# A four-layer graph network on one NeuronCore: two products of the 256-wide layer move to the pass ahead, state and output rows get rings of four, the last pass gathers three turns ahead

## The chip, the cores and the metric

The kernel runs on one core of a Trainium2 chip. The metric is the device time of one launch in microseconds, from the first to the last instruction, with a little around it. A core has a matrix engine (TensorE, PE in the profile; PEld is its weight load), a vector engine (VectorE, DVE), a scalar engine (ScalarE, ACT), a general engine (GpSimd, POOL) and a queue engine (SyncE, SP). Each runs its own list of instructions in order; semaphores are the only tie between lists. SP issues the plain transfers, POOL the indexed ones (gather and scatter); both kinds go through the core's 16 DMA engines.

## What is computed

100,000 nodes of 128 features go through four layers, each followed by a layer normalization. 25,000 edges, sorted by target `dst`, touch at most 25,000 target nodes.

```python
x = layernorm(x + L0(x, edge_attr))         # segment sum of attributes, softplus, two products
x = layernorm(x + L1(x, src, dst, weight))  # (x@Ws + mean_neigh(x)@Wn + b) / 2
x = layernorm(x + L2(x, src, dst))          # relu(x@w_s + segsum((x@w_n)[src]))
x = layernorm(x + L3(x, src, dst))          # two Chebyshev convolutions, K=3, 128 -> 256 -> 128

def cheb(x):                                # lap(h) = segsum(w * h[src], dst)
    t1 = lap(x); t2 = 2*lap(t1) - x
    return x@W[0] + t1@W[1] + t2@W[2] + b
L3 = lambda x: cheb(relu(cheb(x)))
```

With G02 = W[0]-W[2], Gm1 = W[1], G2x2 = 2 W[2] the first convolution is `x@G02 + lap(x)@Gm1 + lap(lap(x))@G2x2 + gb1`; V02 and V12 play the same part for the second.

## The kernel before, in words

A row that no edge ends in needs no neighbour, so the kernel does all layers of it in one pass over the nodes. The rows at the ends of edges go through passes over the edges, 49 turns ("quads") of four tiles of 128 edges. The passes, in order: `tgt0`, `src0`, `nodes`, `index`, then the six that this document is about:

- `L1`, `L2`: gather the source rows from `state1` or `state2`, sum them per target, two products, normalize, store the new state (`state2`, `state3`).
- `T1`: lap(x). Gather from `state3`, weigh, sum; store the sums by rows (`lap1`) and by columns (`lap1_cols`).
- `T2`: gather from `lap1`, weigh, sum; load the same turn's rows of `state3` and of `lap1_cols`; three products of 512 columns for each half of the 256 hidden columns, relu into `hT`; then the product with V02 (`near_out`) and the hidden rows themselves (`state_h`).
- `LH`: gather 256-wide rows of `state_h`, weigh, sum, products with V12; `most_out` = `near_out` + one half, `lap2` = the other.
- `LU`: gather from `lap2`, weigh, sum, add to `most_out`, normalize, and scatter the rows to the output with an indexed transfer (`out_dram`, L615).

A seam stands between passes: every engine drains and waits for all five (`enter`, `leave`), since a pass gathers what the one before stored.

One turn of a pass is spread over the engines. POOL issues four gathers into a slot of `rows`, a ring of four (`gather`, L500 to L508; the slot must have been read, `summed` four back). ACT multiplies them by their weight (`weigh`, L1045 to L1053). PE transposes them to PSUM (`sums`, L1235), DVE does the segment sum as a scan (`carry`, L771), PE multiplies (`first`, `second`), ACT copies transposed operands from PSUM to SBUF (`keep`, L1035) and takes the square root (`root`, L1040), DVE adds, takes moments and normalizes (`finish`, `norm`). The order on each engine is written by hand: `turn(g)` of an engine handles turn g of some steps and g-1 or g+2 of others. In `turn(g)` ACT weighs the rows of g+2 first, then copies, then takes the root of g-1. The state rows of the target side come through `xin`, which has two buffers, and results leave through `outb`, which has two as well; `yTa` has one.

In `LU`, POOL's `turn(g)` issues the gathers of g+2, waits for `out_made` of g-1 and issues the scatters of g-1.

Of the kernel before, what the change touches and what calls it, by code (L numbers as in the profile page):

```python
# [24 lines left out]
ALU = mybir.AluOpType  # L25
# [84 lines left out]
def gnn_kernel(nc, x, src, dst, attr, ew, W1, b1, W2, b2, Wself, bself, Wneigh, bneigh, ws, wn, G1, gb1, G2, gb2, out):  # L110
    ctx = ExitStack()
    with ctx:
# [13 lines left out]
        lap1_cols = dram("lap1_cols", (QUADS, P, 512))  # L126
# [52 lines left out]
        agg_a, agg_b, lap_in = x3, x3b, y0  # L179
# [32 lines left out]
        out_scattered = transfer("out_scattered", LU=4)  # L212
        x_in = transfer("x_in", nodes=1, L1=1, L2=1, T2=1, LH=1, LU=1)
# [4 lines left out]
        lap_arrived = transfer("lap_arrived", T2=1)  # L218
        out_st = transfer("out_st", tgt0=1, src0=1, nodes=1, L1=1, L2=1, T1=1, T2=1, LH=1)
# [90 lines left out]
        def _(sp):  # L310
# [35 lines left out]
            def edge_pass(p, state=None, half=0, store=None):  # L346
                def state_load(g):
                    if state is not None and g.inside(QUADS):

                        if p == "L1":  # L350
                            turned.wait(sp, p, g, back=2)
                        if p in ("L2", "LU"):
                            step.wait(sp, p, g, back=2, k=1)
                        if p in ("T2", "LH"):
                            out_made.wait(sp, p, g, back=2)
                        sp.dma_start(xin[:, g.b], quad_of(state, g, half)).then_inc(x_in.of(g), 16)
                        if p == "T2":
                            first_product.wait(sp, p, g, back=2)
                            v = lap1_cols.rearrange("q p (k d) -> q p k d", k=4)
                            sp.dma_start(lap_in[:, g.b], one(v, g)).then_inc(lap_arrived.of(g), 16)  # L360

                def turn(g):
# [11 lines left out]
                    if store is not None:  # L374
                        sp.dma_start(quad_of(store, g), outb[:, g.b]).then_inc(out_st.of(g), 16)
# [1043 lines left out]
```

## Time and profile before

| | us |
|---|---|
| median of 3 runs | 5069.56 (5067.86 to 5069.94) |
| the profiled execution | 5069.51 |
| its span, first to last instruction | 5067.5 |
| the six passes of the change, from the first gather of `L1` | 2319.75 |

| pass | starts at | lasts | per turn (49) |
|---|---|---|---|
| L1 | 2747.75 | 313.99 | 6.4 |
| L2 | 3061.74 | 263.36 | 5.4 |
| T1 | 3325.10 | 254.65 | 5.2 |
| T2 | 3579.75 | 483.93 | 9.9 |
| LH | 4063.68 | 263.77 | 5.4 |
| LU | 4327.45 | 740.05 | 15.1 |

A pass is taken from its first gather on POOL to that of the next. The shares of the whole span say little here: PE is busy for 69% of it, DVE 66%, POOL 61%, but each pass has a limit of its own, and the first 2747.75 us belong to passes whose instructions the change leaves as they are.

### The profile page before, as it was taken

What the parts mean: (1) busy time and instruction counts of PE and PEld (TensorE: products, weight loads), DVE (VectorE), ACT (ScalarE), POOL (GpSimd) and SP (SyncE); (2) the same over time, 40 slices, a digit from 0 to 9 for tenths busy, and PEclk for the clock granted to TensorE, in tenths of its full rate; (3) what the DMA queues carried; (4) which work ended last, traced back from release to release, by engine and by line L of the source; (5) the groups of instructions that cost most, each with busy time, mean ns of one, the idle gap of its engine ahead of it and who ended that gap; (6) DMA issues with size and microseconds to landing.
All of it is one profiled execution on the core that took longest, in us unless ns stands there. A gap on an engine that the chain in (4) does not pass through costs nothing. (4 is left out here: it accounts for less than half of the span.)

```text
span 5067.5 us, 75410 instructions
## 1 busy us (share of the span) xinstructions
PE 3518.6 (69%) x20986; PEld 2718.7 (54%) x20986; DVE 3326.4 (66%) x13803; ACT 2157.0 (43%) x6428; POOL 3094.2 (61%) x3646
## 2 busy tenths in 40 slices
PE   2877777567799999999996666643799989211111
PEld 1334444566688888888885555633466679200000
DVE  3987777799888888888886997832222256322223
ACT  0002222455588888888885331123344444101000
POOL 0003443788688888888886656767544267455555
PEclk9996666799899999999998888855799999555555
DMA  4004443455322222222222444544455478211111
GB/s 16 1 21 105 110 113 88 138 185 187 130 76 77 78 78 78 77 77 76 77 76 69 136 129 131 157 135 156 152 172 164 159 225 262 76 49 49 50 50 47
DMA packets 399625, 536.46 MB, mean 106 GB/s; under 512 B 164556, under 2 KB 192249, under 8 KB 399212
## 3 DMA queue, kind: packets, MB, share of 16 engines
q1 hardware_dynamic: 327084, 404.22, 24.8%
q0 software_dynamic: 72128, 127.43, 10.2%
q8 instruction: 174, 2.85, 0.2%
q14 instruction: 239, 1.96, 0.1%
HBM read 275.14 MB, written 257.83 MB: 105 GB/s over the span
## 5 line engine op out<-in xcount | busy, mean ns | idle before, releaser
L1235 PE MATMUL ps<-ident,rows 128*128 128x128 f32 x1372 | 343.0, 356 | 940.8 <-ACT rows L1052 738.3
L1235 PEld LDWEIGHTS ps<-ident,rows 128*128 128x128 f32 x1372 | 220.9, 182 | 1026.3 <-ACT rows L1052 711.1
L506 POOL DMA_INDIRECT rows<-state,rows_of_src x588 | 556.5, 946 | 287.0 <-issue 171.1
L1052 ACT ACTIVATE rows<-rows,lap_w 128x128 f32<-128x128 f32 (+1 forms) x784 | 270.6, 416 | 934.3 <-DMA rows<-lap,rows_of_lap 656.6
L506 POOL DMA_INDIRECT rows<-lap,rows_of_lap x392 | 383.8, 979 | 316.9 <-PE ps L1235 181.0
L771 DVE TENSOR_TENSOR_SCAN x<-same,x,ps 128x512 f32<-128x512 uint8 x336 | 428.9, 1276 | 224.7 <-PE ps L1235 192.0
L558 POOL TENSOR_SCALAR x<-u,negm,rs 128x128 f32<-128x128 f32 x980 | 430.4, 448 | 97.9 <-DVE rs L917 95.6
L583 POOL DMA_INDIRECT lk<-node_table,look_idx x392 | 388.6, 991 | 92.2 <-issue 84.9
L1035 ACT ACTIVATE yTa<-ps 128x512 f32<-128x512 f32 x392 | 234.0, 597 | 443.2 <-PE ps L1217 441.4
L1370 PE MATMUL ps<-V,hT 128*128 128x128 f32 x3136 | 403.2, 282 | 5.0 <-ACT hT L1139 5.0
L884 DVE BATCH_NORM_STATS2 bn<-y 128x6 f32<-128x128 f32 x1764 | 379.2, 277 | 21.6 <-POOL y L540 21.5
L1370 PEld LDWEIGHTS ps<-V,hT 128*128 128x128 f32 x3136 | 365.8, 192 | 42.2 <-ACT hT L1139 42.0
L506 POOL DMA_INDIRECT xin<-in_x_dram,dst_g x196 | 203.9, 1040 | 295.5 <-DVE y L836 250.0
L790 DVE RECIPROCAL rs<-sd 128x4 f32<-128x4 f32 x147 | 26.2, 178 | 535.7 <-ACT sd L1040 535.7
L615 POOL DMA_INDIRECT out_dram<-outb,out_row x196 | 195.4, 997 | 292.8 <-DVE outb L794 242.4
L1377 PE MATMUL ps<-yTc,G 128*128 128x512 f32 x784 | 370.9, 596 | 1.9 <-ACT yTc L1035 1.9
L1217 PE MATMUL ps<-ident,x 128*128 128x128 f32 x1372 | 256.7, 320 | 116.7 <-DVE y L857 109.4
L1040 ACT ACTIVATE sd<-mv,consts 128x4 f32<-128x4 f32 x588 | 174.2, 296 | 372.2 <-DVE mv L783 197.9
L1217 PEld LDWEIGHTS ps<-ident,y 128*128 128x128 f32 x1960 | 248.4, 150 | 149.0 <-issue 134.7
L540 POOL TENSOR_TENSOR y<-xin,c0h 128x512 f32<-128x512 f32 x245 | 311.1, 1270 | 23.6 <-DMA xin<-in_x_dram 12.8
L1165 ACT ACTIVATE outb<-y,off,rs 128x128 f32<-128x128 f32 x784 | 322.5, 492 | 0.4 <-DVE off L912 0.4
L1195 PE MATMUL ps<-hb 128*128 128x512 f16 (+1 forms) x1176 | 232.4, 334 | 118.5 <-DVE hb L688 118.5
(224 smaller groups left out, 9710.8 us busy)
## 6 DMA issues: line engine op xcount, KB each, us to landing
state<-outb SPq DMA_DIRECT2D x196, 256.0 KB
state_h<-hb SPq DMA_DIRECT2D x98, 512.0 KB, 3.9
xin<-in_x_dram SPq DMA_DIRECT2D x196, 256.0 KB
out_dram<-outb SPq DMA_DIRECT2D x196, 256.0 KB
xin<-state SPq DMA_DIRECT2D x147, 256.0 KB
rows<-in_edge_attr_10x_dram SPq DMA_DIRECT2D x48, 320.0 KB, 5.0
state<-x3b SPq DMA_DIRECT2D x49, 256.0 KB, 2.0
state<-x SPq DMA_DIRECT2D x49, 256.0 KB, 3.1
```

Of the source, the lines that this page charges most:

```text
L506: gp.indirect_dma_start(out=dest[:, at, k, 0:width], out_offset=None, in_=table_, in_offset=bass.IndirectOffsetOnAxis(ap=index[:, c:c + 1] ...
L540: gp.tensor_tensor(y0[:, g.b], xin[:, g.b], all4(c0h[:, :]), ALU.add).then_inc(y0_made.sem, 1)
L558: i = gp.tensor_scalar(x3[:, g2.b, k, :], u2[:, g2.b, k, :], negm[:, g2.b, k:k + 1], rs[:, 2, g2.b, k:k + 1], ALU.add, ALU.mult)
L583: gp.indirect_dma_start(out=lk[:, g.b, 2 * j:2 * j + 2], out_offset=None, in_=node_table, in_offset=bass.IndirectOffsetOnAxis(ap=look_idx[ ...
L771: v.tensor_tensor_scan(t[0:np_, g.b].rearrange("p k d -> p (k d)"), same[0:np_, 512 * g.c:512 * g.c + 512], ps[0:np_, bk + g.b, :], t[0:np ...
L884: i = v.bn_stats(bn[:, n, k, :], y[:, k, :])
L1052: i = a.activation(rows[:, g.r, k, 0:width], rows[:, g.r, k, 0:width], ACT.Copy, scale=weight[:, c:c + 1])
L1165: i = a.activation(outb[:, g5.b, k, :], y3[:, g5.b, k, :], ACT.Identity, bias=off3[:, g5.b, k:k + 1], scale=rs[:, 3, g5.b, k:k + 1])
L1217: i = t.transpose(bank(bk)[:, k, :], source[:, k, :], ident[:, :])
L1235: i = t.transpose(bank(g.b)[:, k, :], rows[:, g.r, k, 0:P], ident[:, :])
L1370: i = t.matmul(bank(7)[:, k, :], hT[:, j, k, :], V02[:, j, :], start=j == 0, stop=j == 1)
L1377: i = t.matmul(ps[:, 5 + j, :], G02[:, j * P:(j + 1) * P], yTc[:].rearrange("p k d -> p (k d)"), start=True, stop=True)
```

## The change

`T1` now loads the target-side rows of `state3` (`xe`), transposes them and the sums, does the products with Gm1 and G02, adds gb1, and stores the result, 1024 columns, as `h_pre`. `T2` loads `h_pre` instead of `state3` and `lap1_cols`, does only the product with G2x2, and DVE adds `h_pre` to it; relu is then one instruction from SBUF, and `hT` and `u2` serve as two buffers for it. gb2 and x are no longer added in `T2`; `LU` loads `state3` and adds both. State rows come through `xe` and results leave through `oe`, rings of four, loaded three turns ahead. In `L1` the bias goes into PSUM by a product of one row, ACT copies that bank, and ACT instead of DVE writes the normalized rows; the weighing of g+2 moves from the front of ACT's turn to a place behind the square root and that copy. In `LU` the weighing moves behind the root, and POOL gathers three turns ahead.

```diff
-        agg_a, agg_b, lap_in = x3, x3b, y0
+        xe, oe = (sb(n, [P, RING, 4, P]) for n in ("xe", "oe"))
+        agg_a, agg_b, gb_in = x3, x3b, y0
+        hTs = (hT, u2)
+        pre_in = (y0, x3b)
...
+                def more_load(g):
+                    if p == "T2":
+                        pre_added.wait(sp, p, g, back=2)
+                        sp.dma_start(flat(pre_in[g.b]), one(h_pre, g)).then_inc(pre_arrived.of(g), 16)
+                    if p == "LU":
+                        step.wait(sp, p, g, back=2, k=3)
+                        sp.dma_start(gb_in[:, g.b], quad_of(state3, g)).then_inc(x3_in.of(g), 16)
                 def turn(g):
-                    state_load(g.less(-1))
+                    state_load(g.less(-3))
+                    more_load(g.less(-1))
...
-            LEAD = 2
+            LEAD = 3
...
@@ DVE, turn
+                    if p == "T2" and g.inside(QUADS):
+                        first_product.wait(dve, p, g)
+                        pre_arrived.wait(dve, p, g)
+                        h_turned.wait(dve, p, g, back=2)
+                        v.tensor_tensor(flat(hTs[g.b]), ps[:, 6:8, :].rearrange("p n c -> p (n c)"), flat(pre_in[g.b]), ALU.add)\
+                            .then_inc(pre_added.sem, 1)
@@ DVE, finish
                     elif p == "L1":
-                        product.wait(dve, p, g)
-                        stepped(v.tensor_tensor(y3[:, 0], bank(5), all4(b1c[:, :]), ALU.add), g, 1)
+                        self_kept.wait(dve, p, g)
...
                     elif p == "LU":
+                        x3_in.wait(dve, p, g)
+                        stepped(v.tensor_tensor(gb_in[:, g.b], gb_in[:, g.b], all4(gb2_row[:, :]), ALU.add), g, 1)
+                        xe_in.wait(dve, p, g)
+                        stepped(v.tensor_tensor(gb_in[:, g.b], gb_in[:, g.b], xe[:, g.r], ALU.add), g, 2)
                         turned.wait(dve, p, g)
-                        stepped(v.tensor_tensor(y1[:, g.b], bank(4), xin[:, g.b], ALU.add), g, 1)
+                        stepped(v.tensor_tensor(y1[:, g.b], bank(4), gb_in[:, g.b], ALU.add), g, 3)
...
@@ ACT, turn
-                    if p != "T2":
+                    if p not in ("L1", "LU"):
                         weigh(g.less(-2))
+                    if g.inside(QUADS):
+                        take(g)
                     if p == "T2" and g1.inside(QUADS):
+                        product.wait(act, p, g1)
+                        a.activation(oe[:, g1.r], bank(5), ACT.Copy).then_inc(near_kept.sem, 1)
                         h_turned.wait(act, p, g1)
                         a.activation(hb[:, g1.b], wide(2), ACT.Copy).then_inc(h_kept.sem, 1)
                     if p in sd_e.per and g1.inside(QUADS):
                         root(p, g1, sd_e, mv_e, sd[:, 0, g1.b, :], mv[:, 0, g1.b, :, 1], EPS1)
+                    if p == "L1" and g.inside(QUADS):
+                        product.wait(act, p, g)
+                        a.activation(y3[:, g.b], bank(5), ACT.Copy).then_inc(self_kept.sem, 1)
+                    if p in ("L1", "LU"):
+                        weigh(g.less(-2))
+                    if p == "L1" and g1.inside(QUADS):
+                        rs_e.wait(act, p, g1)
+                        for k in range(4):
+                            i = a.activation(oe[:, g1.r, k, :], y1[:, g1.b, k, :], ACT.Copy, scale=rs[:, 0, g1.b, k:k + 1])
+                        i.then_inc(out_made.sem, 1)
                 def take(g):
                     if p == "T1":
+                        keep(p, g, turned_kept, turned, [(first_product, 1)], yTa[:, :, :], 4)
+                        lap_turned.wait(act, p, g)
+                        a.activation(oe[:, g.r], bank(2), ACT.Copy).then_inc(lap_kept.sem, 1)
+                        first_product.wait(act, p, g)
+                        for j in range(2):
+                            i = a.activation(half[:, j, :], ps[:, 6 + j, :], ACT.Identity, bias=gb1_col[:, j:j + 1])
+                        i.then_inc(pre_kept.sem, 1)
+                    if p == "T2":
+                        pre_added.wait(act, p, g)
+                        a.activation(flat(hTs[g.b]), flat(hTs[g.b]), ACT.Relu).then_inc(hidden.sem, 1)
@@ PE, first
                     if p == "L1":
+                        t.matmul(ps[:, 5, :], ones[0:1, :], b1c[0:1, :].unsqueeze(1).to_broadcast([1, 4, P]), start=True, stop=False)
                         for k in range(4):
+                            t.matmul(bank(5)[:, k, :], yTa[:, k, :], A1[:, :], start=False, stop=k == 3)
                     if p == "T1":
+                        lap_kept.wait(pe, p, g, back=1)
+                        turn4(p, g, lap_turned, agg_a[:, g.b], 2)
+                        pre_kept.wait(pe, p, g, back=1)
+                        turned_kept.wait(pe, p, g)
+                        for j in range(2):
+                            for n, (w, r) in enumerate(((Gm1, agg_a[:, g.b]), (G02, yTa[:, :, :]))):
+                                i = t.matmul(ps[:, 6 + j, :], w[:, j * P:(j + 1) * P], r.rearrange("p k d -> p (k d)"),
+                                             start=n == 0, stop=n == 1)
```

What stands in a row on ACT in `L1`. Before, one turn (L1052 weighs, L1035 copies the transposed rows, L1040 is the root):

```order
3126 L1052 ACTIVATE rows<-rows,ew_col 128x128 [waits rows_in_1]
3127 L1052 ACTIVATE rows<-rows,ew_col 128x128 x3
3128 L1035 ACTIVATE yTa<-ps 128x512 [waits product,turned]
3129 L1040 ACTIVATE sd<-mv,consts 128x4 [waits mv_e]
3130 L1052 ACTIVATE rows<-rows,ew_col 128x128 [waits rows_in_2]
```

After, one turn of the same pass (L1064 copies the transposed rows, L1125 the product's bank, L1081 weighs, L1132 writes the normalized rows):

```order
3188 L1064 ACTIVATE yTa<-ps 128x512 [waits product,turned]
3189 L1069 ACTIVATE sd<-mv,consts 128x4 [waits mv_e]
3190 L1125 ACTIVATE y<-ps 128x512 [waits step,product]
3191 L1081 ACTIVATE rows<-rows,ew_col 128x128 [waits rows_in_2]
3192 L1081 ACTIVATE rows<-rows,ew_col 128x128 x3
3193 L1132 ACTIVATE oe<-y,rs 128x128 [waits oe_st_3,rs_e]
3194 L1132 ACTIVATE oe<-y,rs 128x128 x3
3195 L1064 ACTIVATE yTa<-ps 128x512 [waits product,turned]
```

Between the copy that waits for `product` and the next turn's `yTa` stand now the weighing and the four writes.

ACT in `T1` after, one turn (L1143 copies the transposed sums, L1148 adds gb1; before, this pass had only the weighing and one copy on ACT):

```order
3608 L1143 ACTIVATE oe<-ps 128x512 [waits oe_st_3,lap_turned]
3609 L1148 ACTIVATE hb<-ps,gb_col 128x512 [waits more_st_1,first_product]
3610 L1148 ACTIVATE hb<-ps,gb_col 128x512
3611 L1081 ACTIVATE rows<-rows,lap_w 128x128 [waits rows_in_2]
3612 L1081 ACTIVATE rows<-rows,lap_w 128x128 x3
3613 L1064 ACTIVATE yTa<-ps 128x512 [waits first_product,turned]
```

Here too the weighing stands between the step that waits for the products and the copy that lets the next ones begin.

ACT at the start of `LU`, before:

```order
3931 L1052 ACTIVATE rows<-rows,lap_w 128x128 [waits rows_in_2]
3932 L1052 ACTIVATE rows<-rows,lap_w 128x128 x3
3933 L1052 ACTIVATE rows<-rows,lap_w 128x128 [waits rows_in_3]
3934 L1052 ACTIVATE rows<-rows,lap_w 128x128 x3
3935 L1040 ACTIVATE sd<-mv,consts 128x4 [waits mv_e]
```

and after:

```order
4177 L1081 ACTIVATE rows<-rows,lap_w 128x128 [waits rows_in_2]
4178 L1081 ACTIVATE rows<-rows,lap_w 128x128 x3
4179 L1069 ACTIVATE sd<-mv,consts 128x4 [waits mv_e]
4180 L1081 ACTIVATE rows<-rows,lap_w 128x128 [waits rows_in_3]
4181 L1081 ACTIVATE rows<-rows,lap_w 128x128 x3
```

The first root stood behind the weighing of turn 3, and now stands ahead of it; so on through the pass.

## Rows read from the trace of the kernel before

**Rows 1.** Busy time, clock, DMA share by pass, L1 to LU, in order.
```profile
core 0: us, PE busy (x) PEld busy (x) DVE busy (x) ACT busy (x) POOL busy (x), PEclk, DMA share, GB/s
2747.75:3061.74 313.99, 185.06 (x1176) 171.83 (x1176) 267.27 (x931) 101.54 (x294) 185.41 (x197) 0.80 0.41 124
3061.74:3325.10 263.36, 173.51 (x1176) 155.34 (x1176) 212.69 (x735) 42.96 (x98) 186.17 (x196) 0.87 0.50 147
3325.10:3579.75 254.65, 96.71 (x392) 76.76 (x392) 62.66 (x49) 86.29 (x245) 184.91 (x197) 0.50 0.47 152
3579.75:4063.68 483.93, 442.34 (x2156) 285.71 (x2156) 126.36 (x147) 193.29 (x392) 196.23 (x197) 0.98 0.50 160
4063.68:4327.45 263.77, 231.96 (x1960) 223.17 (x1960) 153.91 (x147) 111.01 (x245) 185.33 (x196) 0.96 0.77 245
4327.45:5067.50 740.05, 107.49 (x392) 70.45 (x392) 211.83 (x735) 72.08 (x245) 382.96 (x392) 0.50 0.17 50
```

**Rows 2.** Timeline of LU, one turn: start, us, engine, instructions, idle before.
```profile
4685.88 0.28 ACT L1040 ACTIVATE sd<-mv,consts 128x4 f32<-128x4 f32 x1
4686.41 1.12 DVE L794 TENSOR_SCALAR outb<-y,mv,rs 128x128 f32<-128x128 f32 x4
...
4688.36 1.01 POOL L615 DMA_INDIRECT out_dram<-outb,out_row  x1 [5.22 <-DVE outb L794]
...
4693.56 0.99 POOL L506 DMA_INDIRECT rows<-lap,rows_of_lap  x1 [0.30 <-issue]
...
4697.36 0.94 POOL L506 DMA_INDIRECT rows<-lap,rows_of_lap  x1 [0.30 <-issue]
4699.83 1.28 ACT L1052 ACTIVATE rows<-rows,lap_w 128x128 f32<-128x128 f32 x4 [13.66 <-DMA rows<-lap,rows_of_lap]
...
4703.48 1.02 POOL L615 DMA_INDIRECT out_dram<-outb,out_row  x1 [5.18 <-DVE outb L794]
```

**Rows 3.** Timeline of L1: one turn's pieces.
```profile
2904.28 1.26 ACT L1052 ACTIVATE rows<-rows,ew_col 128x128 f32<-128x128 f32 x4
...
2905.65 1.28 DVE L771 TENSOR_TENSOR_SCAN x<-same,x,ps 128x512 f32<-128x512 uint8 x1
...
2907.19 0.60 ACT L1035 ACTIVATE yTa<-ps 128x512 f32<-128x512 f32 x1 [1.65 <-PE ps L1217]
2907.55 1.13 DVE L844 SCALAR_TENSOR_TENSOR y<-ps,winv,y 128x128 f32<-128x128 f32 x4
...
2908.82 0.46 PE L1259 MATMUL ps<-A,yTa 128*128 128x128 f32 x2 [1.67 <-DVE y L844]
...
2910.57 0.47 PEld L1235 LDWEIGHTS ps<-ident,rows 128*128 128x128 f32 x4
```

**Rows 4.** Timeline of T2: one turn, and VectorE's add beside a gather.
```profile
3804.50 1.02 PE L1282 MATMUL ps<-y,Gm 128*128 128x512 f32 x2
3804.56 0.69 DVE L865 TENSOR_TENSOR outb<-y,xin 128x512 f32<-128x512 f32 x1
...
3804.84 1.23 POOL L506 DMA_INDIRECT rows<-lap,rows_of_lap  x1 [0.30 <-issue]
...
3809.66 0.60 PE L1235 MATMUL ps<-ident,rows 128*128 128x128 f32 x4
...
3809.86 1.26 ACT L1095 ACTIVATE hT<-ps,gb_col 128x512 f32<-128x512 f32 x2 [2.97 <-PE ps L1282]
...
3811.17 2.05 PE L1308 MATMUL ps<-V,hT 128*128 128x128 f32 x16 [0.48 <-ACT hT L1095]
...
3813.93 1.02 PE L1282 MATMUL ps<-y,Gm 128*128 128x512 f32 x2
```

**Rows 5.** Groups by line, whole span: busy us, mean ns of one, idle before.
```profile
L982 DVE TENSOR_TENSOR hb<-ps,gb_row 128x1024 f32<-128x1024 f32 x49 | 59.5, 1214 | 5.6 <-PE ps L1382 5.6
L1160 ACT ACTIVATE hb<-hb 128x1024 f32<-128x1024 f32 x49 | 51.0, 1042 | 3.4 <-DVE hb L982 3.4
```

**Rows 6.** L1260 (a product of L1): first and last start in us.
```profile
L1260 PE MATMUL ps<-wn_c,x x392: 274/276/423, 2767.0 to 3054.1; 128*128 128x128 f32 x196
```

**Rows 7.** Waits of LU: who waited for whom, us in total, times, longest.
```profile
ACT rows L1052 <- DMA rows<-lap,rows_of_lap: 643.2, 49, 15.3
```

More of the change, by code:

```diff
@@ L374, in turn @@
                     if store is not None:
-                        sp.dma_start(quad_of(store, g), outb[:, g.b]).then_inc(out_st.of(g), 16)
+                        sp.dma_start(quad_of(store, g), oe[:, g.r]).then_inc(oe_st.of(g), 16)
+                    if p == "T1":
+                        pre_kept.wait(sp, p, g)
+                        sp.dma_start(one(h_pre, g), hb[:, g.b].rearrange("p k d -> p (k d)")).then_inc(more_st.of(g), 16)
                     if p == "T2":
@@ L383, in edge_pass @@
                 enter(sp, p)
-                state_load(Turn(0))
+                for c in range(3):
+                    state_load(Turn(c))
+                more_load(Turn(0))
                 run_turns(QUADS, LATE[p], turn)
                 if store is not None:
-                    out_st.wait_all(sp, p)
+                    oe_st.wait_all(sp, p)
                 if p in more_st.n:
@@ L1087, in turn @@
                         a.activation(hb[:, g1.b], wide(2), ACT.Copy).then_inc(h_kept.sem, 1)
-                    if p == "T2":
-                        weigh(g.less(-2))
-                    if p == "T2" and g.inside(QUADS):
-                        first_product.wait(act, p, g)
-                        product.wait(act, p, g, back=1)
-                        h_turned.wait(act, p, g, back=1)
-                        for j in range(2):
-                            a.activation(hT[:, j], bank(6 + j), ACT.Relu, bias=gb1_col[:, j:j + 1]).then_inc(hidden.sem, 1)
-                    if g.inside(QUADS):
-                        take(g)
                     if p in sd_e.per and g1.inside(QUADS):
                         root(p, g1, sd_e, mv_e, sd[:, 0, g1.b, :], mv[:, 0, g1.b, :, 1], EPS1)
+                    if p == "L1" and g.inside(QUADS):
+                        product.wait(act, p, g)
+                        step.wait(act, p, g, back=2)
+                        a.activation(y3[:, g.b], bank(5), ACT.Copy).then_inc(self_kept.sem, 1)
[3 more added lines that the diff above has]
+                        rs_e.wait(act, p, g1)
+                        oe_st.wait(act, p, g1, back=RING)
+                        for k in range(4):
+                            i = a.activation(oe[:, g1.r, k, :], y1[:, g1.b, k, :], ACT.Copy, scale=rs[:, 0, g1.b, k:k + 1])
+                        i.then_inc(out_made.sem, 1)
                 def take(g):
@@ L1256, in first @@
                         turned_kept.wait(pe, p, g)
-                        step.wait(pe, p, g, back=1, k=2)
+                        step.wait(pe, p, g, back=1)
+                        t.matmul(ps[:, 5, :], ones[0:1, :], b1c[0:1, :].unsqueeze(1).to_broadcast([1, 4, P]), start=True, stop=False)
                         for k in range(4):
-                            t.matmul(bank(5)[:, k, :], yTa[:, k, :], A1[:, :], start=True, stop=True)
+                            t.matmul(bank(5)[:, k, :], yTa[:, k, :], A1[:, :], start=False, stop=k == 3)
                             i = t.matmul(bank(7)[:, k, :], q[k], wn_c[:, :], start=True, stop=True)
@@ L1304, in second @@
                         hidden.wait(pe, p, g)
-                        step.wait(pe, p, g, back=1, k=1)
+                        near_kept.wait(pe, p, g, back=1)
                         for k in range(4):
                             for j in range(2):
-                                i = t.matmul(bank(5)[:, k, :], hT[:, j, k, :], V02[:, j, :], start=j == 0, stop=j == 1)
+                                i = t.matmul(bank(5)[:, k, :], hTs[g.b][:, j, k, :], V02[:, j, :], start=j == 0, stop=j == 1)
                         i.then_inc(product.sem, 1)
```

146 lines of the change are left out of this document (71 added, 75 removed).

## The prediction

> **What bounds the kernel now.** First the table by pass [rows 1]: the change touches the six passes after 2747.75 us, 2319.75 us together, so only they are read. Then the timeline of one turn in each, for what ends last there.
>
> L2, T1 and LH are bound by GpSimd's gathers: 196 in 185 to 186 us [rows 1], 0.945 each, and 0.30 of idle after each, so 1.25 each and 5.0 a turn. 49 turns make 245 us; the pass is 9 to 19 us longer, for its start and end. L1 is bound by VectorE, busy for 267.27 of 313.99 us [rows 1]: its turn is (3054.1 - 2767.0) / 48 = 5.98 us [rows 6]. T2 is bound by TensorE, 442.34 of 483.93 us at clock 0.98; a turn runs from 3804.50 to 3813.93, 9.43 us [rows 4].
>
> LU is bound by nobody: its busiest engine is GpSimd with 382.96 of 740.05 us [rows 1]. It turns in a ring of waits [rows 2]. The last gather issues at 4697.36, lands, and ScalarE weighs at 4699.83; ScalarE waited 643.2 us for those landings in all [rows 7]. Only behind that weighing comes the square root of the turn before, then VectorE writes the rows, and at 4703.48 GpSimd may scatter; behind its four scatters stand the next four gathers. Turn: 4703.48 - 4688.36 = 15.12 us.
>
> **LU after.** The root now stands ahead of the weighing, and the gathers run three turns ahead, so both parts of the ring are cut. What is late next is GpSimd itself. From the trace: four scatters with their gaps 4693.56 - 4688.36 = 5.20, four gathers 3.80 + 0.94 + 0.30 = 5.04, together 10.24 [rows 2]. VectorE has 211.83/49 = 4.32 us a turn now and gets two adds of 0.69 (row L865 [rows 4]), 5.7: hidden below 10.24. The extra load, 256 KB a turn, goes into DMA engines that are 17% busy [rows 1].
>
> The two adds are not wholly free. L865 adds two operands in SBUF, and the gather that begins in it takes 1.23 us instead of 0.94 [rows 4]: 0.29 more. Two such adds a turn could cost nothing (if they fall into gaps) or twice their full 0.69; I take 0.3 each, by that row. The Trainium skill (SBUF — State Buffer, Who interferes with whom) says that such a pair locks: the later one waits until the first has ended. This trace shows a stretch, of less than the whole add; by the rule the turn would pay the full adds, and the time of that is a rival below.
>
> LU: 49 x (10.24 + 0.6) = 531, and 10 for start, rare gaps and the last landing: 541. Ends: 49 x 10.24 + 10 = 512 and 49 x 11.62 + 10 = 579. **740 - 541 = 199 us saved.**
>
> **T2 after.** TensorE loses four of six products of 512 columns and the transposes of the state rows. One such product takes (3809.66 - 3804.50)/6 = 0.86 us [rows 4]. What is left in a turn: 2 x 0.86 = 1.72; from 3811.17 to 3813.93 the product with V02 and the transposes of the hidden rows, 2.76; four transposes of the sums, about 0.43. Sum 4.9, below GpSimd's 5.0. The new chain on VectorE: product done, 0.2 (3809.66 to 3809.86 [rows 4]), add of 1024 columns from PSUM 1.21 [rows 5], scan 1.28 [rows 3], then the next product 1.72: 4.5, not late. ScalarE: weighing 1.28 [rows 2], relu 1.04 [rows 5], a copy of 512 columns 0.60 [rows 3] and one of 1024, priced as the relu: 4.0, with 1.0 left for waits.
>
> Transfers: the bytes are the same, 1536 KB a turn (512 of `h_pre` for 256 + 256 before). They kept the DMA engines busy for 0.50 x 483.93/49 = 4.94 us a turn [rows 1]; in a turn of 5.0 that would be 98%, while LH, the fullest pass, has 77%. So three resources stand within 0.1 us of each other, and a turn can't sit exactly on all. Lower end 5.02; I take 5.3 (93% DMA), upper end 5.9. With 28 us of edges (31 before: 483.93 - 48 x 9.43, less three products): 28 + 48 x 5.3 = 282. **202 saved**; ends 269 and 311.
>
> **T1 after.** Here work is added, and not under cover. TensorE: 4 x 0.86 = 3.44 of products and a second set of transposes; sum 4.7, which would fit below 5.0. But ScalarE's list makes a ring. The products of turn g end; 0.2 later ScalarE writes them out with the bias, 1.26 (row L1095 has the form [rows 4]); then it weighs the rows of g+3, 1.28; then it copies the transposed state rows of g+1 into the single `yTa`, 0.60 [rows 3]; 0.06 later the products of g+1 start. Ring: 3.44 + 0.2 + 1.26 + 1.28 + 0.60 + 0.12 for steps between instructions = 6.90. That is above GpSimd's 5.0, so the gathers no longer set the pass.
>
> TensorE's clock now counts, since products are on the ring. T1 before has only transposes and a granted clock of 0.50 (all at 1.2 GHz); L2, with 1.7 us of products in 5.0, has 0.87; LH, with 3.4 in 5.0, has 0.96 [rows 1]. T1 after has 3.44 in 7: I take 0.92, so 3.74 for the products and 7.20 for the turn. The Trainium skill (TensorE: Matmul & The Clock Gate, Part 4: PE-mode transpose) says that transposes don't count as busy for the clock. T1 and LU, with transposes alone at 0.50, agree.
>
> T1: 23 (fill and end, from the first gather to the first product, then the last store) + 48 x 7.20 = 369, so **114 lost**. Ends: clock 1: 23 + 48 x 6.90 = 354 (99 lost); clock 0.75: 23 + 48 x 8.05 = 409 (154 lost).
>
> **L1 after.** VectorE loses the add of b1c and the four writes (the latter 1.12 by row L794 [rows 2]), and is no longer the bound. TensorE gains the product of one row, which streams 512 columns: 0.86 by the row of T2, whatever its height. ScalarE gains a copy, 0.60, and four writes. And again its list makes a ring: products of g-1 end; 0.2; copy of their bank 0.60; weighing 1.26; the four writes, of the weighing's form, 1.26; `yTa` of g 0.60; steps 0.14; then the products of g: 0.86 + (2910.57 - 2908.82) = 2.61 [rows 3]. Ring: 6.67 us against 5.98 before. With the clock at 0.87, as in L2: 3.00 for the products, 7.06. L1: 30 of edges (19.3 before the first product, 7.4 behind the last [rows 1, 6], and the longer last turn) + 48 x 7.06 = 369. **55 lost.** Ends: clock 1, 350 (36 lost); clock 0.70: 30 + 48 x 7.79 = 404 (90 lost).
>
> **L2 and LH** get deeper rings only. Their limit is GpSimd's issue, which no ring shortens: 0, at most 5 us saved.
>
> **Sum**, against the profiled execution, 5069.5 (the median is 5069.56, the span 2 us shorter): 5069.5 - 199 - 202 + 114 + 55 = 4837.5. I say **4838**. All ends good: 5069.5 - 228 - 215 + 99 + 36 - 5 = 4757. All bad: 5069.5 - 161 - 173 + 154 + 90 = 4980.
>
> **Rivals.**
>
> *A, T2 waits for `h_pre`.* SyncE issues the load of turn g+2 only behind the hidden rows of g-1, which ScalarE has copied late in turn g+1. If it lands after 7 to 8 us under full DMA engines, two turns take 13: 28 + 48 x 6.5 = 340 for T2, total 4896. For it: 4.94 us of transfers in 5. Against it: the load is wanted only some 5 us later, about what is to be moved in that time.
>
> *B, the adds of LU lock GpSimd out in full.* 579 for LU, total 4876. Against it: 0.29, not 0.69, in the row.
>
> *C, no rings in T1 and L1*, because ScalarE's steps slip into TensorE's own time. Then T1 stays at 255 and L1 falls to gathers, 30 + 48 x 5.0 = 270: 5069.5 - 199 - 202 - 44 = 4625. Against it: `yTa` is single and its copy stands behind all of them in one list.
>
> *D, LU is not freed*, since some other wait ties the scatter to the newest gather: LU stays at 740, total 5037. It would be the change not doing what it says. Against it: rows of g-1 need sums only up to turn g, gathered a whole round of GpSimd earlier.
>
> *E, slower than before: TensorE stays at 1.2 GHz* in L1, T1 and T2, as in T1 now. Products double: L1 30 + 48 x 9.28 = 475 (+161), T1 23 + 48 x 10.34 = 519 (+264), T2 TensorE-bound with 9.8, 498 (+14), LU -199: 5310. It decides from a mean clock of about 0.65 on, where L1 8.07 (+103), T1 8.75 (+188) and T2 7.5 (-96) with LU's -199 come to nothing. Against it: the passes with products show 0.80 to 0.98.
>
> *F, the clock of L1 and T1 falls to 0.70 and 0.75* in the pauses of 3 to 4 us between products: +90 and +154, total 4912.
>
> **Chances.** Forecast (4760 to 4870) 0.50; A 0.15; B 0.11; F 0.06; C 0.09; D 0.05; E 0.04. The range 4750 to 4930 holds the forecast, A, B and F, 0.82. A measurement of this kernel tells 0.2% (10 us) from no change. Slower: E, 0.04. Faster: 0.95. Within: 0.01.
>
> **What would show it.** In the profile after: LU's turn of 10.8 us and GpSimd busy there for some 75% or more with its gathers no longer waiting for the scatter's release; T2's turn of 5.3 at a DMA share above 0.9; T1's turn of 7.2 with `yTa`'s copy directly ahead of the products and gathers waiting for `rows` to be read; L1's turn of 7.1 with the same picture and VectorE idle; clocks of 0.87 and 0.92; gathers of 1.2 us beside LU's adds. Wrong it would be by turns of T1 near 5.0 (no ring), of LU near 15, or of T2 well over 6.

## The result

| | median, us | runs | ratio to before, 95% interval |
|---|---|---|---|
| before | 5069.86 | 5067.86 to 5072.59 | |
| changed | 4940.98 | 4936.97 to 4945.68 | 0.9746, 0.9736 to 0.9757 |

The change makes the kernel 2.5% faster. The prediction had the sign and the way there, but said 4838, with a range to 4930: it is 103 us off, and the time lies 11 us above the range. The profiled execution took 4941.63, its span 4939.8; the span of before was 5067.5.

By pass, from first gather to first gather as in [rows 1]:

| pass | before | predicted | changed | off by |
|---|---|---|---|---|
| ahead of L1 | 2747.75 | 2747.75 | 2748.64 | +0.9 |
| L1 | 313.99 | 369 | 515.45 | **+146** |
| L2 | 263.36 | 263 | 260.85 | -2 |
| T1 | 254.65 | 369 | 351.08 | -18 |
| T2 | 483.93 | 282 | 273.66 | -8 |
| LH | 263.77 | 264 | 262.21 | -2 |
| LU | 740.05 | 541 | 527.91 | -13 |

Five of the six passes are within 18 us, all on the good side, 43 us together. `L1` alone makes the miss, and those 43 us hide part of it. Here is the table of the six passes in the changed kernel, which answers to [rows 1] (columns: the stretch and its length in us, busy time and number of instructions of each engine, TensorE's granted clock as a share of 2.4 GHz, the DMA engines' busy share, GB/s):

```profile
core 0: us, PE busy (x) PEld busy (x) DVE busy (x) ACT busy (x) POOL busy (x), PEclk, DMA share, GB/s
2748.64:3264.09 515.45, 372.88 (x1274) 268.20 (x1274) 184.65 (x686) 182.19 (x539) 184.91 (x196) 0.51 0.24 75
3264.09:3524.94 260.85, 162.06 (x1176) 143.11 (x1176) 212.51 (x735) 42.12 (x98) 185.71 (x196) 0.93 0.50 149
3524.94:3876.02 351.08, 248.95 (x980) 140.03 (x980) 62.66 (x49) 166.71 (x392) 184.92 (x196) 0.97 0.56 184
3876.02:4149.68 273.66, 247.19 (x1568) 191.71 (x1568) 118.25 (x98) 178.75 (x343) 184.97 (x197) 0.96 0.84 283
4149.68:4411.89 262.21, 230.62 (x1960) 221.65 (x1960) 153.91 (x147) 110.53 (x245) 185.30 (x196) 0.97 0.78 246
4411.89:4939.80 527.91, 96.90 (x392) 76.59 (x392) 280.11 (x833) 72.31 (x245) 403.47 (x392) 0.50 0.31 95
```

The reader sees in the first row what went wrong: `L1` had a granted clock of 0.80 before and has 0.51 now, and TensorE is busy for 372.88 us instead of 185.06 with only 98 instructions more. In no other of these passes is the clock lower than before by more than 0.02.

**One turn of L1 after.** The timeline of the changed kernel over one turn, which answers to [rows 3] (start, duration, engine and instructions, in brackets the idle time before and what ended it):

```profile
3006.40 1.11 PE L1279 MATMUL ps<-ident,rows 128*128 128x128 f32 x4 [1.85 <-ACT rows L1081]
3007.31 1.06 PE L1261 MATMUL ps<-ident,xe 128*128 128x128 f32 x4
...
3009.10 2.04 PE L1302 MATMUL ps<-b1c,ones 1*128 1x512 f32 x2 [0.73 <-issue]
3011.07 0.80 PE L1304 MATMUL ps<-A,yTa 128*128 128x128 f32 x2
...
3014.22 0.63 PE L1305 MATMUL ps<-wn_c,x 128*128 128x128 f32 x2
3014.89 0.60 ACT L1125 ACTIVATE y<-ps 128x512 f32<-128x512 f32 x1 [5.71 <-PE ps L1305]
3015.38 1.26 ACT L1081 ACTIVATE rows<-rows,ew_col 128x128 f32<-128x128 f32 x4
3016.55 1.27 ACT L1132 ACTIVATE oe<-y,rs 128x128 f32<-128x128 f32 x4
3018.71 0.60 ACT L1064 ACTIVATE yTa<-ps 128x512 f32<-128x512 f32 x1 [0.89 <-PE ps L1261]
3019.40 2.04 PE L1302 MATMUL ps<-b1c,ones 1*128 1x512 f32 x2 [0.73 <-issue]
```

The order on ScalarE is the predicted ring (here a closed chain of waits; the "rings of four" are buffers): copy of the bank (L1125), weighing, four writes, `yTa`, and then the products. But it turns in 3019.40 - 3009.10 = 10.30 us, not 7.06:

| link | from the rows | predicted | measured | more |
|---|---|---|---|---|
| products and hand-over | 3009.10 to 3014.89 | 3.20 | 5.79 | +2.59 |
| copy, weighing, writes | 3014.89 to 3016.55 + 1.27 | 3.12 | 2.93 | -0.19 |
| wait for TensorE's transposes of `xe` | 3017.82 to 3018.71 | 0 | 0.89 | +0.89 |
| `yTa` and the step to the products | 3018.71 to 3019.40 | 0.74 | 0.69 | -0.05 |

The third link was not in the sum. The transposes of `rows` and then of `xe` come behind the weighing and take from 3006.40 to 3008.37 at the slow clock, too long for ScalarE's four writes to hide. From copy to copy (L1125) 44 of the 48 turns of the pass took 10.29 to 10.31 us and four were shorter, so the mean is 10.14: 48 x (10.14 - 7.06) = 148, and with 28 us for the start and end of the pass instead of 30 these are the 146 of the table.

**T1 after.** The changed kernel's timeline, one turn:

```profile
3701.28 1.10 PE L1321 MATMUL ps<-x,Gm 128*128 128x512 f32 x2 [1.78 <-ACT yTa L1064]
...
3704.99 1.27 ACT L1148 ACTIVATE hb<-ps,gb_col 128x512 f32<-128x512 f32 x2 [3.37 <-PE ps L1321]
3706.15 1.27 ACT L1081 ACTIVATE rows<-rows,lap_w 128x128 f32<-128x128 f32 x4
3707.32 0.58 ACT L1064 ACTIVATE yTa<-ps 128x512 f32<-128x512 f32 x1
3708.05 1.10 PE L1321 MATMUL ps<-x,Gm 128*128 128x512 f32 x2 [1.78 <-ACT yTa L1064]
```

The ring is there link by link: products, write-out with the bias, weighing, `yTa`, products. It turns in 3708.05 - 3701.28 = 6.77 us; 6.90 was worked out for clock 1 and 7.20 for 0.92, and the clock is 0.97.

**LU after.** The changed kernel's timeline, one turn, which answers to [rows 2]:

```profile
4700.15 0.67 DVE L889 TENSOR_TENSOR y<-y,gb_row 128x512 f32<-128x512 f32 x1
4700.21 1.47 POOL L529 DMA_INDIRECT rows<-lap,rows_of_lap  x1 [0.31 <-issue]
4700.86 0.69 DVE L891 TENSOR_TENSOR y<-y,xe 128x512 f32<-128x512 f32 x1
...
4704.50 0.94 POOL L529 DMA_INDIRECT rows<-lap,rows_of_lap  x1 [0.30 <-issue]
4705.75 1.02 POOL L638 DMA_INDIRECT out_dram<-oe,out_row  x1 [0.30 <-issue]
...
4710.98 1.47 POOL L529 DMA_INDIRECT rows<-lap,rows_of_lap  x1 [0.30 <-issue]
```

The scatter waits for nothing but its own gap of 0.30, where it had waited 5.2 us for VectorE. GpSimd goes without a stop and turns in 4710.98 - 4700.21 = 10.77 us (10.84 predicted). The first gather is issued while VectorE's two adds run, takes 1.47 instead of 0.94, and so 10.24 + 0.53 = 10.77. Over the pass the turns are between 10.4 and 10.9: GpSimd's own work is 403.47 us and 392 gaps of 0.30, 521 us in all or 10.63 a turn, and 7 us are left for the start and end.

**T2 after.** The changed kernel's timeline of one turn, which answers to [rows 4], and three rows of its waits in this pass (who waited for whom: us in total, times, longest):

```profile
4003.49 1.88 PE L1330 MATMUL ps<-x,G2x 128*128 128x512 f32 x4
4005.70 1.23 DVE L845 TENSOR_TENSOR hT<-ps,y 128x1024 f32<-128x1024 f32 x1 [2.69 <-DMA y<-h_pre]
4008.30 1.88 PE L1330 MATMUL ps<-x,G2x 128*128 128x512 f32 x4
```

```profile
POOL rows L529 <- issue: 59.4, 195, 0.3
DVE u L845 <- DMA x3b<-h_pre: 51.2, 17, 4.2
DVE hT L845 <- DMA y<-h_pre: 35.8, 12, 4.0
```

From product to product 4.81 us here; over the pass, with 28 us for its start and end as predicted, (273.66 - 28) / 48 = 5.1. The load of `h_pre` does come last in 29 of 49 turns, the mechanism of rival A. It doesn't reach the gathers: between its 196 gathers GpSimd had its own gap of 0.30 and no other wait. The pass ends 29.25 us after the last gather is issued, though, where `LH` ends 17.50 after, so some 12 us may be due to those late loads or to T2's longer chain of steps; no run tells the two apart.

### The profile page after: what moved, and what is told of

Same layout as the page of the kernel before. It is cut to its first block and busy times, and to the rows that moved or that the text cites. A ratio compares the mean times of both kernels' runs of the same rounds, so it can differ in the third digit from the quotient of the medians.

```text
span 4939.8 us, 75892 instructions
## 1 busy us (share of the span) xinstructions
PE 3640.0 (74%) x21084; PEld 2775.2 (56%) x21084; DVE 3303.5 (67%) x13607; ACT 2302.7 (47%) x6771; POOL 3100.2 (63%) x3646
## 5 line engine op out<-in xcount | busy, mean ns | idle before, releaser
L1279 PEld LDWEIGHTS ps<-ident,rows 128*128 128x128 f32 x1372 | 210.5, 175 | 896.8 <-ACT rows L1081 554.3
L1081 ACT ACTIVATE rows<-rows,lap_w 128x128 f32<-128x128 f32 (+1 forms) x784 | 270.6, 418 | 611.2 <-DMA rows<-lap,rows_of_lap 470.2
L1064 ACT ACTIVATE yTa<-ps 128x512 f32<-128x512 f32 x392 | 233.7, 596 | 458.1 <-PE ps L1261 456.2
L1261 PE MATMUL ps<-ident,y 128*128 128x128 f32 x1960 | 272.7, 285 | 35.6 <-POOL y L563 33.3
L1196 ACT ACTIVATE unused<-y 128x128 bf16<-128x128 f32 x980 | 289.7, 310 | 0.0
L960 DVE SCALAR_TENSOR_TENSOR y<-ps,rs,b1c 128x128 f32<-128x128 f32 x980 | 276.1, 344 | 16.5 <-PE ps L1403 3.3
L1403 PE MATMUL ps<-A,yTa 128*128 128x128 f32 x1960 | 280.7, 287 | 1.8 <-ACT yTa L1064 1.7
```

The costliest lines, as they stand in the source:

```text
L1081: i = a.activation(rows[:, g.r, k, 0:width], rows[:, g.r, k, 0:width], ACT.Copy, scale=weight[:, c:c + 1])
L1261: i = t.transpose(bank(bk)[:, k, :], source[:, k, :], ident[:, :])
L1279: i = t.transpose(bank(g.b)[:, k, :], rows[:, g.r, k, 0:P], ident[:, :])
```

## The experiments

All edits are to the changed kernel. Where only one execution was looked at, passes are compared, not sums.

**1 to 4: what holds L1?** The suspect was the bias product: a product of one row and 512 columns, ahead of the products of A1. It was given 128 rows, removed, undone with all the rest of L1, and given 32 rows.

```diff
-t.matmul(ps[:, 5, :], ones[0:1, :], b1c[0:1, :].unsqueeze(1).to_broadcast([1, 4, P]), start=True, stop=False)
+t.matmul(ps[:, 5, :], ident[:, :], b1c[:, :].unsqueeze(1).to_broadcast([P, 4, P]), start=True, stop=False)
```

> The changed kernel, but L1's bias goes into PSUM by a product over 128 rows (identity times a tile whose rows all hold the bias) and not over one row: the same columns, the same instructions, the same result. In the changed kernel L1 takes 515 us, 10.3 a turn, at a granted clock of 0.51. Theory R (a product that fills one row of the array does not keep TensorE's clock up, and the pass then stays at 1.2 GHz): clock of L1 0.85 to 0.95, turn about 7.0, L1 about 365 us, total about 4792. Rival P (the clock falls for the pauses of TensorE in the ring, whatever is multiplied): L1 stays at 515 and clock 0.51, total 4941.

Measured: 4835.18 us (4822.17 to 4838.19), ratio to before 0.9540 (0.9524 to 0.9556; so all ratios below). The row of L1 in the table of the passes:

```profile
2748.32:3142.39 394.07, 251.13 (x1274) 194.29 (x1274) 184.62 (x686) 182.08 (x539) 184.89 (x197) 0.81 0.33 99
```

The same number of instructions, the same columns through the same engine, and the pass is 121 us shorter at a clock of 0.81. So the pauses alone, which this edit left in place, did not keep the clock down. It is not all that was expected (some 365 us at 0.85 to 0.95). The timeline of this kernel shows two turns:

```profile
2949.85 1.58 PE L1302 MATMUL ps<-b1c,ident 128*128 128x512 f32 x2 [0.73 <-issue]
...
2958.05 1.10 PE L1302 MATMUL ps<-b1c,ident 128*128 128x512 f32 x2 [0.73 <-issue]
...
2958.98 0.38 PE L1304 MATMUL ps<-A,yTa 128*128 128x128 f32 x2
...
2964.60 2.05 PE L1302 MATMUL ps<-b1c,ident 128*128 128x512 f32 x2 [0.73 <-issue]
```

In the second turn the product has the full clock, with 2958.98 - 2958.05 = 0.93 us to the next one (0.86 in the sum), and the turn is 2964.60 - 2958.05 = 6.55: the ring of 6.67 that was worked out for clock 1. The turn ahead of it took 8.20. Over the pass, from copy to copy, 22 of 48 turns took 6.55 and most others 7.9 to 9.5, with a mean of 7.62. So the ring was sized rightly for the full clock; the mean clock was not.

Experiment 2 removes the product; the bias of that layer is left out of the sum.

```diff
-t.matmul(ps[:, 5, :], ones[0:1, :], b1c[0:1, :]...
...
-t.matmul(bank(5)[:, k, :], yTa[:, k, :], A1[:, :], start=False, stop=k == 3)
+t.matmul(bank(5)[:, k, :], yTa[:, k, :], A1[:, :], start=True, stop=True)
```

> The changed kernel without L1's one-row product; the bias of that layer is left out of the computation. Theory R: the products that are left, 1.75 us, have the clock of L1 before (0.80 to 0.9), ring 1.75/0.85 + 4.06 = 6.1, L1 about 325 us, total about 4750. Rival P: the pauses are as long and the work is less, so the clock stays at 0.5; the ring loses 1.7 to 2 us of 10.3, L1 about 425, total about 4852.

Measured: 4823.51 us (4822.47 to 4830.09), ratio 0.952 (0.9504 to 0.9535). Row of L1:

```profile
2739.40:3136.68 397.28, 254.70 (x1176) 227.51 (x1176) 184.59 (x686) 182.19 (x539) 185.43 (x196) 0.60 0.32 98
```

Neither theory had this. The pass gains about as much as in experiment 1, but by having a shorter ring, at a clock of only 0.60. So the products that L1 has otherwise do not hold the clock at this pace. With the bias product over 128 rows ahead of them it is 0.81, and over one row 0.51; the longer ring may have its part in the step from 0.60 to 0.51. The one-row product is therefore not the whole cause: the forecast's 0.87 would have been missed without it too.

Experiment 3 undoes all of L1's arithmetic: VectorE adds the bias and writes the rows, ScalarE weighs first. The rings of four stay.

```diff
+stepped(v.tensor_tensor(y3[:, 0], bank(5), all4(b1c[:, :]), ALU.add), g, 1)
...
-    if p not in ("L1", "LU"):
+    if p not in ("LU",):
         weigh(g.less(-2))
...
-    if p == "L1" and g.inside(QUADS):
-        a.activation(y3[:, g.b], bank(5), ACT.Copy).then_inc(self_kept.sem, 1)
...
-            i = a.activation(oe[:, g1.r, k, :], y1[:, g1.b, k, :], ACT.Copy, scale=rs[:, 0, g1.b, k:k + 1])
```

> The changed kernel with L1's arithmetic undone: VectorE adds the bias and writes the normalized rows, ScalarE weighs first in its turn and does neither copy nor writes there; rings of four and all else stay. Both theories: the turn goes back to about 6.0 us, L1 to 314, total about 4740. If the deeper rings or the loads three turns ahead were what slows L1, it would stay near 515.

Measured: 4740.86 us (4736.17 to 4748.48), ratio 0.9357 (0.9341 to 0.9372). Row of L1:

```profile
2740.24:3054.89 314.65, 185.71 (x1176) 172.36 (x1176) 267.09 (x931) 101.55 (x294) 185.90 (x196) 0.80 0.40 123
```

L1 is back at the 313.99 us of [rows 1], and the kernel is 200 us faster than the changed one. Even with the bias on 128 rows, then, the new L1 loses 80 us (394 against 314): the ring took over from VectorE, which it was to relieve. Beside experiment 2 this row says more: the products of TensorE are the same 1176 instructions in both, but 314.65 / 49 = 6.4 us a turn went with a clock of 0.80, and 397.28 / 49 = 8.1 us with 0.60. The slower clock makes the products of the ring longer; whether the longer turn in its part lowers the clock, so that the ring feeds back on itself, is what these two rows suggest, but the two kernels differ on ScalarE and VectorE as well, and no run varies the turn alone.

Experiment 4 has the bias product on 32 rows of `ones` (the bias counts 32 times). Experiments 9 and 10 use 64 and 96 rows in the same way (the bias counts 64 and 96 times):

```diff
-t.matmul(ps[:, 5, :], ones[0:1, :], b1c[0:1, :].unsqueeze(1).to_broadcast([1, 4, P]), start=True, stop=False)
+t.matmul(ps[:, 5, :], ones[0:32, :], b1c[0:32, :].unsqueeze(1).to_broadcast([32, 4, P]), start=True, stop=False)
```

> The changed kernel with L1's bias product over 32 rows of ones (so the bias is added 32 times over; that part of the result is changed). Theory R in its graded form (the fewer rows, the less it counts): 32 rows count little too, clock of L1 between 0.5 and 0.8, L1 400 to 515. Theory R in a form where only the one-row case is special: as with 128 rows, about 365. Rival P: 515.

> The changed kernel with L1's bias product over 64 rows of ones (the bias is then added 64 times over; that part of the result is changed). With 1 and with 32 rows L1 took 515 us at clock 0.51, with 128 rows 394 at 0.81. Graded theory (the more rows, the more a product counts for the clock): clock between 0.51 and 0.81, L1 between 394 and 515. Step theory (only a product over all rows counts): 515. Rival (what counts is the identity as operand, not the rows): 515 too, and so with 96.

> The changed kernel with L1's bias product over 96 rows of ones (the bias is then added 96 times over; that part of the result is changed). Graded theory: between the result for 64 rows and that for 128, L1 below 450. Step theory or identity theory: 515.

Measured, one execution each: 4943.13, 4900.12 and 4840.86 us. Rows of L1 with 32 rows, 64 rows and 96 rows, each from its own kernel's table:

```profile
2747.12:3262.77 515.65, 373.12 (x1274) 268.46 (x1274) 184.62 (x686) 182.13 (x539) 184.96 (x197) 0.51 0.24 75
```

```profile
2753.45:3220.02 466.57, 324.13 (x1274) 232.58 (x1274) 184.55 (x686) 182.18 (x539) 185.03 (x197) 0.62 0.27 83
```

```profile
2751.29:3161.76 410.47, 267.62 (x1274) 207.87 (x1274) 184.58 (x686) 182.15 (x539) 185.11 (x196) 0.77 0.32 95
```

| rows of the bias product | none | 1 | 32 | 64 | 96 | 128 |
|---|---|---|---|---|---|---|
| L1, us | 397 | 515 | 516 | 467 | 410 | 394 |
| granted clock | 0.60 | 0.51 | 0.51 | 0.62 | 0.77 | 0.81 |

In the middle four of these six only the height of one product of `ones` differs (and with it how often the bias counts); the last has the identity as its other operand. The mean clock rises with the rows from 32 on. Since 64 and 96 rows multiply by `ones` as one row does, it isn't the identity matrix of experiment 1 that does it.

The clocks of the middle cases are means of two kinds of turn. With 64 rows 25 of 48 turns took 10.30 us or more and 11 took 6.75, in stretches. Two such stretches of the kernel with 64 rows, in the same table as above, the first over two turns and the second over three:

```profile
2875.50:2896.11 20.61, 15.45 (x52) 11.11 (x52) 7.53 (x28) 7.42 (x22) 7.55 (x8) 0.50 0.26 77
2904.47:2924.72 20.25, 12.50 (x78) 9.03 (x78) 11.29 (x42) 11.13 (x34) 10.64 (x12) 1.00 0.39 113
```

So the same instructions take 10.30 us a turn at 1.2 GHz and 6.75 at 2.4. With one row 44 of the 48 turns are of the slow kind; from 64 rows on, the more rows, the larger the share of the pass at the full clock.

**5: is T1 held by the ring in ScalarE's list?** The weighing moves from the front of the turn to where ScalarE waits for the products anyway.

```diff
-    if p not in ("L1", "LU"):
+    if p not in ("L1", "LU") and not (p == "T1" and g.inside(QUADS)):
         weigh(g.less(-2))
...
     a.activation(oe[:, g.r], bank(2), ACT.Copy).then_inc(lap_kept.sem, 1)
+    weigh(g.less(-2))
     first_product.wait(act, p, g)
```

> The changed kernel; in T1 ScalarE weighs the rows of g+2 behind the copy of the sums, where it waits for the products, and no longer between the write-out of the products and the copy of yTa. Ring theory (products, write-out, weighing, yTa bound T1): the turn falls by the weighing, 6.77 to 5.5, T1 351 to about 288, total 4941 to about 4880. Rival (T1 is bound by TensorE's work or by transfers): T1 stays near 351.

Measured: 4882.16 us (4875.01 to 4889.61), ratio 0.963 (0.9614 to 0.9646). Row of T1, then its timeline:

```profile
3527.11:3820.71 293.60, 247.34 (x980) 139.63 (x980) 62.64 (x49) 166.92 (x392) 184.88 (x197) 0.97 0.67 220
```

```profile
3650.11 1.10 PE L1322 MATMUL ps<-x,Gm 128*128 128x512 f32 x2 [0.62 <-ACT yTa L1064]
...
3653.82 1.26 ACT L1149 ACTIVATE hb<-ps,gb_col 128x512 f32<-128x512 f32 x2 [2.21 <-PE ps L1322]
3654.97 0.60 ACT L1064 ACTIVATE yTa<-ps 128x512 f32<-128x512 f32 x1
3655.71 1.10 PE L1322 MATMUL ps<-x,Gm 128*128 128x512 f32 x2 [0.62 <-ACT yTa L1064]
```

The same instructions with the same durations, the weighing elsewhere, and the turn falls by the 1.17 us that it took of the ring (3706.15 to 3707.32 in the changed kernel): 5.60 instead of 6.77. That settles the ring: of T1's 96 us, 57 came from where the weighing stood in the list. The write-out now stands directly ahead of `yTa`.

**6 to 8: what freed LU?** The change cut two links (the gathers' lead of three turns, and the root ahead of the weighing) and gave it rings of four. Each link was put back alone, then both.

```diff
-            LEAD = 3
+            LEAD = 2
```

> The changed kernel with GpSimd two turns ahead in LU, as before, but the root still ahead of the weighing. If either of the two moves alone cuts LU's ring of waits: LU about 528, total 4941. If the third turn ahead is what frees it: LU about 15 us a turn, 740, total about 5153.

```diff
-    if p not in ("L1", "LU"):
+    if p not in ("L1",):
         weigh(g.less(-2))
...
-    if p in ("L1", "LU"):
+    if p in ("L1",):
         weigh(g.less(-2))
```

> The changed kernel with LU's weighing first in ScalarE's turn, as before, but GpSimd three turns ahead. If either move alone cuts the ring: LU about 528, total 4941. If the order on ScalarE is what frees it: LU near 740, total about 5153.

> The changed kernel with both moves of LU undone (two turns ahead, weighing first); rings of four, the load of state3 and the two adds stay. Ring theory: LU back to about 15 us a turn, 735 to 760, total about 5155. Rival (the rings of four, which let two more turns of rows and outputs stand, are what frees LU): LU stays at 528.

Measured, one execution each: 4947.38, 4946.67 and 5166.02 us. Rows of LU in the three kernels, in this order:

```profile
4416.94:4945.60 528.66, 96.70 (x392) 76.77 (x392) 279.99 (x833) 72.19 (x245) 403.13 (x392) 0.50 0.31 95
```

```profile
4414.42:4944.80 530.38, 107.14 (x392) 70.52 (x392) 279.86 (x833) 72.20 (x245) 404.07 (x392) 0.50 0.31 94
```

```profile
4412.14:5164.20 752.06, 107.44 (x392) 70.41 (x392) 279.39 (x833) 72.09 (x245) 393.58 (x392) 0.50 0.22 67
```

The timeline of the last, with the wait of [rows 2] in it again:

```profile
4701.45 1.02 POOL L638 DMA_INDIRECT out_dram<-oe,out_row  x1 [5.30 <-DVE oe L821]
...
4716.88 1.01 POOL L638 DMA_INDIRECT out_dram<-oe,out_row  x1 [5.25 <-DVE oe L821]
```

Either cut alone frees LU (529 and 530 against 528 us); with neither the ring of waits is there, 15.4 us a turn, although the buffers of four stay. The two edits do one thing twice, and the deeper buffers alone do not free LU. Whether either edit would do as well with buffers of two was not tried.

**11: what do LU's two adds cost?** They go to TensorE, as products with the identity into the bank in which the transposes end, and VectorE keeps one add.

```diff
-stepped(v.tensor_tensor(gb_in[:, g.b], gb_in[:, g.b], all4(gb2_row[:, :]), ALU.add), g, 1)
-stepped(v.tensor_tensor(gb_in[:, g.b], gb_in[:, g.b], xe[:, g.r], ALU.add), g, 2)
-stepped(v.tensor_tensor(y1[:, g.b], bank(4), gb_in[:, g.b], ALU.add), g, 3)
+stepped(v.tensor_tensor(y1[:, g.b], bank(4), xe[:, g.r], ALU.add), g, 1)
...
+t.matmul(ps[:, 4, :], ident[:, :], all4(gb2_row[:, :]), start=True, stop=False)
+t.matmul(ps[:, 4, :], ident[:, :], gb_in[:, g.b].rearrange("p k d -> p (k d)"), start=False, stop=False)
+for k in range(4):
+    i = t.matmul(bank(4)[:, k, :], q[k], ident[:, :], start=False, stop=k == 3)
```

> The changed kernel; in LU gb2 and the rows of state3 are added by TensorE (products with the identity into the same bank) and not by VectorE's two adds of operands in SBUF. Theory (those adds stretch GpSimd's issue, 10.77 us a turn against 10.24): LU falls by 49 x 0.53 = 26 us, 528 to 502, total about 4915. Rival (the stretch is from the fuller DMA engines): LU stays at 528, total 4941. A third way: products with the identity on TensorE at 1.2 GHz become the bound, LU above 528.

Measured: 4923.72 us (4920.98 to 4926.38), ratio 0.9711 (0.9696 to 0.9726). Row of LU:

```profile
4416.32:4924.60 508.28, 246.79 (x784) 149.82 (x784) 216.92 (x735) 72.20 (x245) 383.84 (x392) 0.71 0.32 99
```

GpSimd's busy time falls by 403.47 - 383.84 = 19.6 us, and the pass by the same 19.6. So the adds cost LU 0.40 us a turn through GpSimd's instructions, on average, and nothing else that shows. Expected were 26 us, from the 0.53 of the one turn shown.

**12: all that helped, together** (3, 5 and 11), with the diffs above.

> The changed kernel with L1's arithmetic as before, T1's weighing moved and LU's adds on TensorE. If the three add up: 4941 - 200 - 59 - 26 = 4656 us. If they collide (T1's faster transfers, LU's TensorE), up to 4700.

Measured: 4664.08 us (4659.64 to 4668.13), ratio to before 0.9201 (0.9189 to 0.9214). Rows of L1, T1 and LU:

```profile
2745.72:3060.04 314.32, 186.88 (x1176) 173.84 (x1176) 267.00 (x931) 101.43 (x294) 185.81 (x196) 0.80 0.40 124
...
3322.60:3615.75 293.15, 246.83 (x980) 139.37 (x980) 62.62 (x49) 167.09 (x392) 185.00 (x196) 0.97 0.68 220
...
4153.28:4662.10 508.82, 254.28 (x784) 156.62 (x784) 217.18 (x735) 72.19 (x245) 384.44 (x392) 0.72 0.32 98
```

Alone the three gave 200, 59 and 17 us against the changed kernel; 4940.98 - 276 = 4665 is what they give together. So the three losses add up, within 1 us, and don't act on each other here. This kernel is faster than both others, by 8.0% than before and by 277 us than the changed one.

## Why the prediction was right and wrong

**The step that failed** is the last term of L1: "With the clock at 0.87, as in L2: 3.00 for the products, 7.06", and with it the end of the range, "clock 0.70". The measured clock is 0.51, almost all of the pass at 1.2 GHz. The forecast took the clock of a neighbour pass and did not ask what is in the turn. L2 has no product of one row; L1 after has one of 512 columns, which takes the ring's time and does not keep the clock up. With the same product over 128 rows the clock is 0.81, and 121 of the 146 us are gone. The remaining 25 are turns of 7.62 on average, where 7.06 was forecast. The neighbour's clock did not hold for the rest of the turn either: without the bias product it is 0.60 (experiment 2). What in the new order of L1 brings it from the 0.80 of experiment 3 to that 0.60 stays open.

"0.86 by the row of T2, whatever its height" was right as a duration and wrong as a price: at the full clock the product took 0.93 us, in the changed kernel 3011.07 - 3009.10 = 1.97, and it left the products behind it at half the clock too.

**The ring of L1** was right in the links that it had and, at the full clock, in its size (6.55 in experiment 1 against 6.67). At half the clock it grew by one more link that the sum did not have, TensorE's transposes of `xe` ahead of `yTa`, 0.89 us.

**Rival E** had the mechanism, TensorE at 1.2 GHz, and gave L1 475 us for it; measured are 515, mostly for that link (48 x 0.89 = 43). But it was put as one case for L1, T1 and T2 together, and so got 0.04. It came true in L1 alone; T1 and T2 had 0.97 and 0.96. Against it stood "the passes with products show 0.80 to 0.98": those were passes before, and none had a product of one row. The chance should have been given pass by pass: a range that holds E for L1 alone (+106 on the forecast) would have reached 4944.

**T1** was right: ring of 6.90 at clock 1, measured 6.77. The clock was better than the 0.92 taken, and 48 x (7.20 - 6.77) = 21 us hold all of the 18; that gain was luck. **Rival F** (0.75 there) was wrong. **Rival C** (no rings) was wrong: experiment 5 moves one link, and the turn falls by what that link takes.

**LU** was right, 10.77 against 10.84, with GpSimd's issue as the bound. The stretch by the adds was taken as 0.6; it is 0.53 in the turn shown and 0.40 on average (experiment 11). 49 x (10.84 - 10.63) = 10 us, and 7 instead of 10 for the start and end of the pass, are the 13 of the table. It wasn't told apart before that one of the two cuts is enough. **Rival B** (full lock, 579) was wrong: the two adds take 0.67 + 0.69 = 1.36 us, and GpSimd lost 0.53. The Trainium skill (SBUF — State Buffer, Who interferes with whom) calls the shared port pair an exclusive lock; this trace does show the cost of such a meeting, 1.47 us for a gather that takes 0.94 otherwise, but not the adds' full length. **Rival D** (LU not freed) was wrong.

**T2** was right in that three resources nearly meet: turn 5.1, GpSimd's 5.0. The DMA engines were busy for 0.84, not 0.93, at 283 GB/s. **Rival A's** late load exists, 87 us of VectorE's waits in 29 turns, and costs the pass some 12 us at the most, measured against the end of `LH`, not 58. L2 and LH came out at the foreseen 0 to 5 us less.

## What to carry to other kernels

A moved instruction has to be priced with its place in an in-order list: `T1` lost 57 us through one weighing that stood between the write-out of one turn and the operand of the next, and `LU` won 212 us by one such place. Take TensorE's clock for each pass by itself and from what its products are: to put a bias in by a product of one row to spare VectorE an add of 0.67 us (mean of L841 before) cost 121 us in 49 turns against the same product over 128 rows. And two cuts through one ring are one gain; put them back one by one before crediting both.

## What the runs showed of the hardware

- TensorE's granted clock followed the rows of one product of 512 columns in a turn: 0.51 with 1 or 32 rows, 0.62 with 64, 0.77 with 96, 0.81 with 128 (there with the identity as the other operand); without the product it was 0.60, in a shorter turn. The Trainium skill (TensorE: Matmul & The Clock Gate, Part 1) says that the clock is set by how busy TensorE has been of late. If busy is what the profile counts, the rows here say otherwise, and they decide for this kernel: in L1 the share was 372.88 of 515.45 us at a clock of 0.51, and with the bias product over 128 rows 251.13 of 394.07, a smaller one, at 0.81; in T1 after it was 248.95 of 351.08 at 0.97. These shares hold transposes too, and the same work counts for more at the lower clock.
- With the same 1176 instructions of TensorE in the pass, the clock was 0.80 at 6.4 us a turn and 0.60 at 8.1 (experiments 3 and 2; which of the two brings the other is not shown).
- Transposes alone leave the clock at 0.50 (LU after). With two products of 512 columns more in a turn, and plain products with the identity in place of four of the eight transposes, it was 0.71 (experiment 11).
- A gather issued while VectorE adds two operands in SBUF took 1.47 us in the turn shown, instead of 0.94.

Why the clock counts rows is not shown beyond these runs. Nor was it tried apart whether T1 holds 0.97 for its products' height, their number or their place.
